# Same-destination flags of the norm's scans: read from PSUM in place of SBUF

### Which function is being tuned?

```python
# layer 0: 6250 nodes of 8x16 features, 5 edge types
x = layernorm(x + segment_sum(einsum(W[type6], x[src]), dst))
# layer 1: twice, with log_softmax, a residual and a layernorm after the second
def rgcn_conv(x, src, dst, edge_type, W, root, bias):
    x_src = x[src]
    msg = sum over r of where(edge_type == r, x_src @ W[r], 0)
    cnt = zeros((num_nodes, 8)).at[dst, edge_type].add(1.0)
    norm = 1.0 / maximum(cnt[dst, edge_type], 1.0)
    return segment_sum(msg * norm[:, None], dst) + x @ root + bias
```

### Which lines change?

`keep` is turned by TensorE block by block (128 flags wide, 53 blocks, of which the last overlaps its neighbour), copied by ScalarE to SBUF (into the first half of `hot`, which is unused during the norm), and turned back by TensorE, so that it lies in PSUM (banks 0 to 6) in its old layout. The blocks go in sets of eight, one set after another. A bf16 identity and a zero column are added, and four semaphores; both scans read `keep_ps` in place of `keep`. VectorE waits for its flag instructions before it signals `keep_ready`, and for the last set before the first round.

```diff
--- before.py
+++ after.py
@@ -749,7 +749,7 @@
 
 
 class Norm:
-    def __init__(self, nc, env, s, ps):
+    def __init__(self, nc, env, s, ps, hot):
         self.nc, self.env = nc, env
         s = Scope(nc, s.ctx, s.prefix + "n")
         self.count = env.big0
@@ -759,12 +759,18 @@
         self.in_first, self.in_last = both[:, 0:COLS], both[:, COLS:2 * COLS]
         self.mine = self.in_first
         self.rel = env.big3[:, :].bitcast(BF16)[:, 0:COLS]
-        self.keep = env.big3[:, :].bitcast(BF16)[:, COLS:2 * COLS + 1]
+        self.keep = env.big3[:, :].bitcast(BF16)[:, COLS:2 * COLS + 2]
+        self.keep_ps = ps[:, 0:3584].bitcast(BF16)
+        self.keep_turn_ps = ps[:, 3584:4096].bitcast(BF16)
+        self.keep_turned = hot[:, 0, :, :].rearrange("p a b -> p (a b)").bitcast(BF16)
+        self.keep_at = [c * P for c in range(PER)] + [COLS + 2 - P]
+        self.keep_sets = [self.keep_at[n:n + CH] for n in range(0, PER + 1, CH)]
         small = ps[:, 3584:4096]
         self.ends_ps = small[0:RELS, 0:2 * P].rearrange("r (j p) -> r j p", j=2)
         self.start_ps = small[:, 2 * P:2 * P + 2 * RELS].rearrange("p (j r) -> p j r", j=2)
         self.wide_ps = small[:, 0:2 * P].rearrange("p (j q) -> p j q", j=2)
         self.turn_ps = [ps[:, b * 512:(b + 1) * 512].rearrange("q (k p) -> q k p", k=4) for b in (5, 6)]
+        self.ident = s.sb("ident", [P, P], BF16)
         self.before = s.sb("before", [P, 1], I32)
         self.after = s.sb("after", [P, 1], I32)
         self.flag = s.sb("flag", [P, 2])
@@ -778,9 +784,10 @@
         self.start_row = s.sb("start_row", [RELS, 2, P])
         self.start = s.sb("start", [P, 2, RELS])
         (self.padded, self.type_in, self.dst_in, self.summed, self.wide_ready, self.wide_turned, self.turned,
-         self.rows_ready, self.returned, self.step, self.norm_ready, self.list_turned, self.list_read) = map(s.sem, (
+         self.rows_ready, self.returned, self.step, self.norm_ready, self.list_turned, self.list_read,
+         self.keep_ready, self.keep_out, self.keep_read, self.keep_back) = map(s.sem, (
              "padded", "type_in", "dst_in", "summed", "wide_ready", "wide_turned", "turned", "rows_ready", "returned",
-             "nstep", "norm_ready", "list_turned", "list_read"))
+             "nstep", "norm_ready", "list_turned", "list_read", "keep_ready", "keep_out", "keep_read", "keep_back"))
         self.batches = PER // 4
 
     def sp(self, sp):
@@ -796,6 +803,19 @@
 
     def pe(self, pe):
         nc, ident = self.nc, self.env.ident
+        pe.wait_ge(self.keep_ready, 1)
+        for n, starts in enumerate(self.keep_sets):
+            if n:
+                pe.wait_ge(self.keep_read, n)
+            for j, a in enumerate(starts):
+                last = nc.tensor.transpose(self.keep_turn_ps[:, j * P:(j + 1) * P], self.keep[:, a:a + P],
+                                           self.ident[:, :])
+            last.then_inc(self.keep_out, 1)
+            pe.wait_ge(self.keep_read, n + 1)
+            for j, a in enumerate(starts):
+                last = nc.tensor.transpose(self.keep_ps[:, a:a + P], self.keep_turned[:, j * P:(j + 1) * P],
+                                           self.ident[:, :])
+            last.then_inc(self.keep_back, 1)
         pe.wait_ge(self.wide_ready, 1)
         for j in range(2):
             nc.tensor.transpose(self.wide_ps[:, j, :], self.wide[:, j, :], ident[:, :]).then_inc(self.wide_turned, 1)
@@ -816,6 +836,12 @@
             last.then_inc(self.list_turned, 1)
 
     def act(self, act):
+        for n, starts in enumerate(self.keep_sets):
+            act.wait_ge(self.keep_out, n + 1)
+            if n:
+                act.wait_ge(self.keep_back, n)
+            width = len(starts) * P
+            self.nc.scalar.copy(self.keep_turned[:, 0:width], self.keep_turn_ps[:, 0:width]).then_inc(self.keep_read, 1)
         view = self.env.big0[:, :].rearrange("q (p k) -> q k p", k=PER)
         for n in range(self.batches):
             act.wait_ge(self.list_turned, n + 1)
@@ -829,10 +855,14 @@
         nc.vector.memset(self.norm[:, :].bitcast(I32)[:, LAST_VALID:], 0).then_inc(self.padded, 1)
         dst = self.count[:, :].bitcast(I32)
         typ = self.norm[:, :].bitcast(I32)
+        st(nc.vector.tensor_copy(self.ident[:, :], env.ident[:, :]))
+        st(nc.vector.memset(self.keep[:, COLS + 1:COLS + 2], 0.0))
         dve.wait_ge(self.dst_in, 48)
         st(nc.vector.tensor_tensor(self.keep[:, 1:COLS], dst[:, 1:COLS], dst[:, 0:COLS - 1], ALU.is_equal))
         st(nc.vector.memset(self.keep[:, 0:1], 1.0))
         st(nc.vector.tensor_tensor(self.keep[:, COLS:COLS + 1], dst[:, COLS - 1:COLS], self.after[:, :], ALU.is_equal))
+        st.wait()
+        dve.sem_inc(self.keep_ready, 1)
         st(nc.vector.tensor_tensor(self.flag[:, 0:1], dst[:, 0:1], self.before[:, :], ALU.is_equal))
         st(nc.vector.tensor_tensor(self.flag[:, 1:2], dst[:, 0:1], dst[:, COLS - 1:COLS], ALU.is_equal))
         first = self.carry_col(st, dst, 0)
@@ -886,13 +916,14 @@
         st(nc.vector.tensor_copy(self.start[:, :, :], self.start_ps[:, :, :]))
         st.wait()
         count = self.count
+        dve.wait_ge(self.keep_back, len(self.keep_sets))
         for r in range(RELS):
             st(nc.vector.tensor_scalar(self.mine, self.rel, float(r), None, ALU.is_equal))
             st.wait()
-            st(nc.vector.tensor_tensor_scan(count[:, :], self.keep[:, 0:COLS], self.mine, self.start[:, 0, r:r + 1],
+            st(nc.vector.tensor_tensor_scan(count[:, :], self.keep_ps[:, 0:COLS], self.mine, self.start[:, 0, r:r + 1],
                                             ALU.mult, ALU.add))
             st.wait()
-            st(nc.vector.tensor_tensor_scan(count[:, ::-1], self.keep[:, COLS:0:-1], count[:, ::-1],
+            st(nc.vector.tensor_tensor_scan(count[:, ::-1], self.keep_ps[:, COLS:0:-1], count[:, ::-1],
                                             self.start[:, 1, r:r + 1], ALU.mult, ALU.max))
             st.wait()
             st(nc.vector.copy_predicated(self.norm[:, :], self.mine.bitcast(U16), count[:, :]))
@@ -924,7 +955,7 @@
                     "root_in", "other_in", "bias_added"))
         idx_in = [s.sem(f"idx_in{b}") for b in range(RING)]
         landed = [s.sem(f"landed{b}") for b in range(RING)]
-        norm = Norm(nc, env, s, ps) if first_layer else None
+        norm = Norm(nc, env, s, ps, hot) if first_layer else None
         sums = [ps[:, b * 512:b * 512 + GROUP * FEAT] for b in range(2)]
         lane_ps = ps[:, 2 * 512:2 * 512 + P]
         scale_ps = ps[:, 3 * 512:3 * 512 + SPAN]
```

### What does the profiler show before the change?

How to read it: one execution, slowest core, us unless ns; L and a number is a source line. 1 busy time by engine, 2 the same in 40 slices (tenths; PEclk the granted TensorE clock), 3 DMA queues, 4 the chain that set the end, 5 groups by cost and what they waited for, 6 DMA issues and landing times. The chain is left out here.

```text
span 19954.9 us, 176031 instructions
## 1 busy us (share of the span) xinstructions
PE 8832.7 (44%) x35275; PEld 7745.8 (39%) x35276; DVE 3970.6 (20%) x4654; ACT 265.0 (1%) x590; POOL 13732.8 (69%) x14217
## 2 busy tenths in 40 slices
PE   6565054444444444444445444444444444444444
PEld 2343054344334433444344333443344434443444
DVE  2223921111111111111112211111111111111113
ACT  1000000000000000000000000000000000000000
POOL 1672877777777777777770577777777777777760
PEclk9556555555555555555555655555555555555555
DMA  2122100000000000000000300000000000000000
GB/s 80 53 53 97 9 8 7 7 7 7 7 7 7 7 7 7 7 7 7 7 7 1 64 7 7 7 7 7 7 7 7 7 7 7 7 7 7 7 6 7
DMA packets 659119, 295.78 MB, mean 15 GB/s; under 512 B 351447, under 2 KB 628204, under 8 KB 657794
## 3 DMA queue, kind: packets, MB, share of 16 engines
q0 software_dynamic: 455680, 168.10, 7.7%
q1 hardware_dynamic: 202690, 124.50, 2.5%
q10 hardware_dynamic: 402, 0.09, 0.0%
HBM read 207.97 MB, written 87.17 MB: 15 GB/s over the span
## 5 line engine op out<-in xcount | busy, mean ns | idle before, releaser
L108 POOL DMA_INDIRECT l_rows<-table,l_idx x13312 | 12862.2, 966 | 4952.9 <-issue 4054.7
L988 PE MATMUL l_ps<-l_rows,l_hot 128*128 x28160 | 6326.9, 375 | 0.0
L988 PEld LDWEIGHTS l_ps<-l_rows,l_hot 128*128 128x128 f32 x28160 | 6137.4, 330 | 395.0 <-issue 395.0
L985 PE MATMUL l_ps<-l_zero 1*128 1x128 f32 x3520 | 1339.9, 482 | 9697.2 <-issue 9627.7
L985 PEld LDWEIGHTS l_ps<-l_zero 1*128 1x128 f32 x3520 | 872.8, 306 | 9835.7 <-issue 9758.4
L1019 DVE TENSOR_TENSOR all_big<-all_big,l_ps 128x128 f32 x1760 | 506.8, 288 | 10839.5 <-PE l_ps L988 10839.5
L1025 DVE TENSOR_TENSOR l_hot<-l_ps,all_local 128x1024 f32<-128x1024 f32 x1760 | 2123.7, 1217 | 5.8 <-issue 5.6
L108 POOL DMA_INDIRECT s_rows<-table,s_idx x832 | 785.6, 944 | 320.7 <-issue 251.3
L1038 DVE TENSOR_TENSOR l_rows<-l_rows,l_ps 128x1024 f32<-128x1024 f32 x208 | 254.0, 1221 | 3542.8 <-DMA l_rows<-table,l_idx 3542.2
L514 PE MATMUL s_ps<-s_zero 1*128 1x512 f32 x448 | 343.8, 906 | 440.1 <-issue 378.2
L517 PEld LDWEIGHTS s_ps<-s_rows,s_hot 128*128 128x128 f32 x1792 | 373.4, 317 | 140.8 <-issue 140.8
(11 more groups left out here) (172 smaller groups left out, 1815.0 us busy)
## 6 DMA issues: line engine op xcount, KB each, us to landing
l_rows<-table,l_idx POOLq DMA_INDIRECT x13312, 2.3
table<-midt_out SPq DMA_DIRECT2D x49, 512.0 KB
table<-x1t_out SPq DMA_DIRECT2D x48, 512.0 KB, 2.7
table<-ed_out SPq DMA_DIRECT2D x48, 320.0 KB, 2.1
s_rows<-table,s_idx POOLq DMA_INDIRECT x832, 2.6
idx_d<-ed_typ SPq DMA_DIRECT2D x2, 3328.0 KB, 9.4
l_idx<-idx_d SPq DMA_DIRECT2D x208, 32.0 KB, 1.8
ed_typ<-in_edge_type_dram SPq DMA_DIRECT2D x2, 2912.0 KB
```

Of the source, the lines that this page charges most:

```text
L108: pool.indirect_dma_start(out=out[:, j, :], out_offset=None, in_=table, in_offset=bass.IndirectOffsetOnAxis(ap=idx[:, j:j + 1], axis=0)).t ...
L985: nc.tensor.matmul(sums[g % 2], zero[:, :], zero[:, :], start=True, stop=False, skip_group_check=True)
L988: last = nc.tensor.matmul(sums[g % 2][:, bass.ds((v % GROUP) * FEAT, FEAT)], hot[:, g % 2, j, :], rows[:, bass.ds(v // GROUP, 1), :].rearr ...
```

### How fast was the old version?

| | us |
|---|---|
| median of three runs | 19951.57 |
| the profiled execution | 19956.64 |
| its span, first to last instruction | 19954.9 |
| GpSimd busy | 13732.8 (69%) |
| TensorE busy (matmul / weight load) | 8832.7 (44%) / 7745.8 (39%) |
| VectorE busy | 3970.6 (20%) |
| ScalarE busy | 265.0 (1%) |
| gathers of both layers, L108 into l_rows, x13312 | 12862.2, mean 966 ns |
| norm: first flag instruction to last copy | 1940.8 to 2450.5 |
| layer l1: first gather, last gather | 1925.06, 10530.07 |

### Faster or slower?

The kernel now needs 1.0% less time.

The changed kernel takes **19745.61 us** (median), the kernel before 19952.73 us beside it; the ratio is 0.9896, with a 95% interval of 0.9878 to 0.9913. The forecast was 19746.0 us with a range of 19737 to 19763. One of the four runs of the changed kernel took 23843.58 us at a granted clock of 0.222; it counts in the median and not in the ratio, and the three others have a median of 19744.33 us. The profiled execution took 19741.01 us (span 19739.3), 215.6 us less than the one of before.

A forecast was written before the change was run, and what follows sets the result against it. GpSimd's gathers in layer l1 were taken as the bound; 274.3 us of hold less 68.7 that stays gives 205.6 gained, transposes and small edits costing 0, so 19746.0 us from the median 19951.57, range 19737 to 19763.

The forecast's parts named there:

- The bound: Layer l1: its length is the sum of GpSimd's gathers, 1.2484 us each when steady, lost or won one for one.
- The hold before: Norm of l1, kernel before: 25 gathers take 305.49 us instead of 31.2 unheld, so VectorE's holding costs 274.3 us.
- The scans free of hold from PSUM: Norm's two scans a round: with one tensor input in PSUM they hold GpSimd's gathers for nothing.
- The hold that stays: Unchanged compare, predicated copy and L900 in the norm: still hold gathers for 68.7 us, between 64 and 74.
- The scans' length: Norm's scans reading PSUM: 14.08 us each, unchanged.
- The ring's slack: Ring of 832 gathers in l1: GpSimd, running earlier, still has 35.0 us before the full ring stops it.
- The transposes: TensorE and ScalarE before the norm: 45 us, bounds 35 and 75, covered by 134 us, so cost 0.
- The total: Whole kernel: 205.6 us gained, giving 19751.0 us from the profiled execution and 19746.0 from the median.

The follow-up runs named there:

- experiment 1: Changed kernel with both scans reading the flags from SBUF again, the transposes to PSUM still made but unused; 19950.3 us, ratio 0.9999 to the kernel before.
- experiment 2: Changed kernel with only the forward scan taking the flags from PSUM, the backward scan reading SBUF; 19843.12 us, ratio 0.9945.
- experiment 6: Changed kernel with the mask made by the slower, summing compare in place of the plain one; 19753.24 us, ratio 0.9901.
- experiment 3: Changed kernel with two or six more reciprocals, results unused, at the norm's end; 19794.21 us with two, 19961.92 us with six.
- the run with two: Changed kernel with two more reciprocals, results unused, ahead of the norm's own; 19794.21 us, ratio 0.9921.
- experiment 4: Kernel before, scans reading SBUF and no transposes of the flags, with six more reciprocals at the norm's end; 19961.71 us.

### Why was the prediction right, step by step?

- **The bound.** GpSimd's gathers bound l1 one for one: held. 208.5 us less hold (below) and 211.3 us less layer. The other 2.8 us lie in the pitch behind the norm, 1.2487 us before and 1.2483 in the changed kernel; with the scans reading SBUF again (experiment 1) it is 1.2482, so they are not the change's.
- **The hold before, 274.3 us.** It was a count of rows and stands; experiment 1 restores it. (The 35 gathers beside the reciprocal are 34 of 0.94 us and the last 0.04 us of the held one; nothing hangs on it.)
- **The scans free of hold from PSUM.** Held, by the trace of after and by experiment 2. The rule of the Trainium skill that spoke against it ("SBUF — State Buffer", § Who interferes with whom) has two halves. That two SBUF inputs of a VectorE instruction contend with a GpSimd instruction that reads SBUF fits this trace: the gather has `l_idx`, a tile in SBUF, among its inputs. That such an instruction does not stall the making of descriptors, which the page calls inferred, does not fit, if a gather is no more than that: a held gather takes 13.6 to 14.5 us. Whether the indices' read or the descriptors are what waits, no run here shows. The same section's rule that `tensor_scalar` can contend in its two-port modes but not in the form that also writes out its accumulator agrees with experiment 6 (7.67 us with the copy alone, 8.71 with the fast compare behind it).
- **The hold that stays.** Forecast 68.7 us. The long gathers above sum to 1.39 (the first) + 8.32 + 6 x 7.77 + 9.51 = 65.8 us beyond 0.94 each. This term was mis-sized by 2.9 us, inside its ends, because I took the held gather's start as random over its cycle. It isn't: with the fast compare behind the copy each hold ends at a fixed place (0.12 us after the compare), the next gather begins 0.30 us later, and 23 cycles of 1.2484 us on, the held one begins 0.87 us after L929, in every round but the first. The rows of before gave all of that, and 7.8 us instead of 8.2 could have been worked out. 274.3 - 65.8 = 208.5.
- **The scans' length.** 14.08 us from PSUM, forward and backward, bf16: as taken.
- **The ring's slack.** Forecast 35.0 us; by the same reckoning the trace of after has 32.1 (833rd gather at 3047.57, the ninth span's add at 3015.50), less by the hold's 2.9 us, by which GpSimd is further ahead. Measured it is 33.0 and 32.7 (experiment 3), because the 833rd gather can start some 0.8 us before that add (3101.82 and 3102.57 in the run with two). The slack of the kernel before was worked out as 240.6 us and measured as 241.1 (experiment 4). So the ring was the change's real neighbour: the gain was within 33 us of where it would have begun to be cut.
- **The transposes.** Covered, as forecast, so the cost of 0 held; but 20.2 us lie below my lower bound of 35. The step that failed is the price of one transpose: 0.33 us from the fp32 rows, while eight bf16 ones take 1.03 us, 0.13 us each. A bound from rows of another type is no bound below. It cost nothing here only because the cover was long.
- **The total.** 205.6 forecast, 207.1 between the medians (208.4 with the three other runs alone). The profiled execution was forecast at 19751.0 and took 19741.01: 2.9 us of that is the hold, 2.8 the pitch, 4.3 the other stages. The mechanism accounts for 208.5; that the median came within 0.4 us of 19746.0 is luck of the runs' spread.

### What carries over to other kernels?

When GpSimd issues indirect DMAs, look for long gathers beside long VectorE instructions. In this kernel two tensor inputs from SBUF hold the gather until the instruction ends, and moving one of them to PSUM frees it even though the instruction gets no faster. An engine that is not the bound can take time from the one that is, and an instruction that is longer but holds nothing can be the cheaper one. Before counting such a gain, work out how much further ahead the freed engine may run before a ring stops it: here the limit was 33 us away.

### What did the runs show of the hardware that was not expected?

- Eight bf16 transposes of 128 x 128 take 1.03 us on TensorE at the granted clock of 0.50 (0.13 us each), against 0.25 to 0.27 us each in runs of eight fp32 ones in the kernel before, at the same granted clock.
- A scan whose first tensor is bf16 in PSUM, read forward or backward across seven banks, takes 14.08 us for 6656 elements, as from SBUF; the forecast took this without a row for it.
- The predicated copy is hardly faster with 2-byte operands: 7.10 us in bf16, 7.53 us in fp32, for 6656 elements.
- With the compare of 1.89 us behind the predicated copy, the held gather of a round takes 8.71 us; with the summing compare of 7.09 us it takes 7.67 us.
